# Graph layer on 8 cores: the last column search goes ahead of tile 0, the own nodes' scaling goes from VectorE to GpSimd

## The chip, the cores and the metric

The kernel runs on the 8 cores of one Trainium2 chip; each core computes 512 of the 4096 output rows, and no core talks to another. The metric is the device time in microseconds (us) of the slowest core. Five engines of a core are spoken of by the profile's short names: PE (TensorE), DVE (VectorE), ACT (ScalarE), POOL (GpSimd) and SP (SyncE, which here only issues plain transfers). Transfers run on 16 DMA engines per core.

## The reference

```python
h = jnp.maximum(_layernorm(x, axis=-1), 0.0)          # x: 4096 x 256
A = adj + jnp.eye(N)                                   # adj: 4096 x 4096 of 0 and 1, sparse
deg = A.sum(axis=1)
dinv = jnp.where(deg > 0, jax.lax.rsqrt(deg), 0.0)
A = A * dinv[:, None] * dinv[None, :]
R = h[:2048] @ weightr
D = h[2048:] @ weightd
out = leaky_relu(A @ jnp.concatenate([R, D]) + bias, 0.01)
result = x + out
```

## The kernel before, in words

A core owns 512 nodes (4 own tiles of 128). The other 3584 nodes stand in 28 tiles of 128, numbered t = 0 to 27, and seven chunks k = 0 to 6 of four tiles each. For every other node that any own node is joined to, the core needs the node's row of x and the node's degree, which is the sum of its whole row of adj. Rows of nodes that are joined to no own node are not fetched.

**Columns.** SP issues the own columns and then the seven chunks of 4 x 128 x 512 columns (L207, 1 MB each) into `adjT`. For a chunk, `find_needed(k)` on DVE (L360 to L363) takes the largest element of each row, and writes into `fetch` either the node's row number or a number out of bounds; it then counts `fetch_ready` up by four. PE sums all columns with a vector of ones (L597), which gives the own nodes' degrees.

**Gathers.** POOL's queue holds 28 gathers in a row: an indirect DMA for each tile (L243 for tiles 0 to 23, L247 for 24 to 26, L252 in three parts for 27) fetches the rows [x, adj] of the needed nodes into `slots`, a ring of 6. Gather t waits for `fetch_ready` of its tile and, from t = 6 on, for tile t - 6 to be done with its slot: `act_summed` (ACT) and `dve_taken` (DVE). Each gather is spread over the 16 DMA engines, and it counts as landed when all of them have finished their part of it.

**Tiles.** When tile t has landed, ACT sums 2176 of its 4096 columns (`sum_tile`, L266), and DVE (`take_tile`) makes the layer norm's statistics (L383), sums the other columns (L369) and writes the rectified row into `g` (L375). Pairs of tiles then get their scale: DVE inverts the degrees (`invert_pair`, L391 to L401), ACT takes the root, DVE refines it (`scales_of_pair`, L408 to L411), ACT scales `g` (L287), and PE multiplies it with `adjT` into `z_ps` (L606). The last four tiles go another way (`DIRECT`): their product with the weights is made early, and their scale is put on it at the very end.

**Own nodes.** After tile 4, DVE makes `own_in` and `own_inv` from the degrees (`own_degrees`); after tile 5 has been summed, ACT takes the root into `own_root` (L320, `OWN_ROOT_AT = 5`). After tile 6, DVE runs `scale_own` (L502 to L515): six small steps that depend on each other, four products of 128x128 into `dinv_diag`, four of 128x256 into `g_own` (named own_rows in the profile). PE waits for `dinv_diag` after tile 3 to spread it over all partitions (L622), and for `g_own` from tile 4 on (L628).

**Order.** Every engine's order is written out by hand, and each engine works strictly in that order. DVE's main loop is where the change is made:

```python
for k in range(MASKS_FIRST):          # 6: chunks 0 to 5
    find_needed(k)
    ...
for t in range(DIRECT[0]):            # tiles 0 to 23
    take_tile(t)
    if MASKS_FIRST + t < OTHER_CHUNKS:    # chunk 6, after tile 0
        find_needed(MASKS_FIRST + t)
    ...
    if t == SCALE_OWN_AT:             # 6
        scale_own()
```

Of the kernel before, what the change touches and what calls it, by code (L numbers as in the profile page):

```python
# [11 lines left out]
ALU = mybir.AluOpType  # L12
# [8 lines left out]
OWN_TILES = OWN // P  # L21
# [8 lines left out]
PAIRS = DIRECT[0] // 2  # L30
CHUNK = 4
OTHER_CHUNKS = OTHERS // CHUNK
MASKS_FIRST = 6
NORM_DIRECT_AFTER = 4
OWN_COLUMNS_AFTER = 1
OPEN_AT = 4
# [7 lines left out]
DEG_ROW_AT = 2  # L44
OWN_DEGREES_AT = 4
OWN_ROOT_AT = 5
SCALE_OWN_AT = 6
DINV_ROW_AT = 9
SPREAD_AFTER = 3
OWN_ADDS_AFTER = (4, 6, 16, 18)  # L50
# [6 lines left out]
FLOOR = 2.0 ** -100  # L57
# [7 lines left out]
def build_program():  # L65
    nc = bacc.Bacc("TRN2", target_bir_lowering=False, num_devices=CORES)
# [14 lines left out]
    with ExitStack() as ctx:  # L81
        def sb(name, shape, dt=F32):
            return ctx.enter_context(nc.sbuf_tensor(name, shape, dt))
# [4 lines left out]
        def sem(name):  # L88
            return ctx.enter_context(nc.semaphore(name))
# [4 lines left out]
        g_own = y_sb = sb("own_rows", [P, OWN_TILES, C])  # L94
# [6 lines left out]
        ident = sb("ident", [P, P])  # L101
# [21 lines left out]
        own_in = sb("own_in", [P, OWN_TILES, 2])  # L123
        own_inv = sb("own_inv", [P, OWN_TILES, 2])
        own_root = sb("own_root", [P, OWN_TILES, 2])
        own_fix = sb("own_fix", [P, OWN_TILES, 2])
        own_kept = sb("own_kept", [P, OWN_TILES])
        dinv_own = sb("dinv_own", [P, OWN_TILES])
        c_own = sb("c_own", [P, OWN_TILES])
        dinv_diag = sb("dinv_diag", [P, OWN_TILES, P])  # L130
# [15 lines left out]
        pool_step = sem("pool_step")  # L146
# [15 lines left out]
        deg_turned = sem("deg_turned")  # L162
        own_inverse_ready = sem("own_inverse_ready")
        own_rooted = sem("own_rooted")
        own_ready = sem("own_ready")
        dinv_diag_ready = sem("dinv_diag_ready")
        dinv_row_made = sem("dinv_row_made")
# [48 lines left out]
        @block.gpsimd  # L216
        def _(pool):
            nc.gpsimd.memset(ones[:], 1.0)
            nc.gpsimd.memset(last_sums[:, 0:1], 1.0)
            nc.gpsimd.memset(ident[:], 0.0).then_inc(pool_step, 1)  # L220
            pool.wait_ge(pool_step, 1)
            nc.gpsimd.affine_select(out=ident[:], in_=ident[:], compare_op=ALU.not_equal, fill=1.0, base=0,
                                    pattern=[[-1, P]], channel_multiplier=1)
            nc.gpsimd.iota(code[:, 0:DIRECT[0]], pattern=[[P, DIRECT[0]]], base=-NONE, channel_multiplier=1,
                           allow_small_or_imprecise_dtypes=True)
            nc.gpsimd.iota(code[:, DIRECT[0]:LAST], pattern=[[P, LAST - DIRECT[0]]], base=-NONE, channel_multiplier=1,
                           allow_small_or_imprecise_dtypes=True)
            nc.gpsimd.iota(code[:, LAST:], pattern=[[0, 1]], base=-NONE, channel_multiplier=1,
                           allow_small_or_imprecise_dtypes=True).then_inc(consts_ready, 1)
            for s in (3, 4, 5):  # L230
                nc.gpsimd.memset(slots[:, s, :], 0.0).then_inc(slot_cleared[s], 1)  # L231

            pool.wait_ge(columns_in[OPEN_AT], 16)
            for t in range(OTHERS):
                pool.wait_ge(fetch_ready, t + 1)
                if t < RING:
                    pool.wait_ge(slot_cleared[t], 1)
                else:
                    pool.wait_ge(dve_taken, t - RING + 1)
                    pool.wait_ge(act_summed, t - RING + 1)  # L240
                at = bass.IndirectOffsetOnAxis(ap=fetch[:, t:t + 1], axis=0)
                if t < DIRECT[0]:
                    nc.gpsimd.indirect_dma_start(  # L243
                        out=slots[:, t % RING, :], out_offset=None, in_=table[:, :], in_offset=at,
                        bounds_check=DIRECT[0] * P - 1, oob_is_err=False).then_inc(got[t % RING], 16)
                elif t < LAST:
                    nc.gpsimd.indirect_dma_start(  # L247
                        out=slots[:, t % RING, C:ROW], out_offset=None, in_=direct_rows[:, :], in_offset=at,
                        bounds_check=(LAST - DIRECT[0]) * P - 1, oob_is_err=False).then_inc(got[t % RING], 16)
                else:  # L250
                    for n, (a, b) in enumerate(LAST_PARTS):
                        nc.gpsimd.indirect_dma_start(  # L252
                            out=slots[:, t % RING, C + a:C + b], out_offset=None, in_=last_parts[n][:, :],
                            in_offset=at, bounds_check=P - 1, oob_is_err=False).then_inc(got_last[n], 16)

        @block.scalar
        def _(act):
# [88 lines left out]
        def _(dve):  # L346
            steps = [0]

            def mark(ins):
                ins.then_inc(dve_step, 1)  # L350
                steps[0] += 1
                return steps[0]

            def step(ins):
                dve.wait_ge(dve_step, mark(ins))

            def find_needed(k):
                s = slice(k * CHUNK, (k + 1) * CHUNK)
                dve.wait_ge(columns_in[k], 16)
                step(nc.vector.tensor_reduce(most[:, s], adjT[:, s, :], AX_X, ALU.max, apply_absolute_value=True))  # L360
                step(nc.vector.scalar_tensor_tensor(out=picked[:, s], in0=most[:, s], scalar=0.0, in1=code[:, s],
                                                    op0=ALU.is_gt, op1=ALU.mult))
                nc.vector.tensor_scalar(fetch[:, s], picked[:, s], float(NONE), None,  # L363
                                        ALU.add).then_inc(fetch_ready, CHUNK)
# [131 lines left out]
            def own_degrees():  # L496
                dve.wait_ge(deg_turned, 1)
                step(nc.vector.tensor_scalar(own_in[:, :, 0], deg_ps[:, 0:OWN_TILES], FLOOR, None, ALU.max))
                nc.vector.reciprocal(own_inv[:], own_in[:]).then_inc(own_inverse_ready, 1)
                step(nc.vector.tensor_scalar(own_kept[:], own_in[:, :, 0], FLOOR, None, ALU.is_gt))  # L500

            def scale_own():  # L502
                dve.wait_ge(own_rooted, 1)
                step(nc.vector.tensor_tensor(own_fix[:], own_root[:], own_root[:], ALU.mult))
                step(nc.vector.tensor_tensor(own_fix[:], own_fix[:], own_in[:], ALU.mult))
                step(nc.vector.tensor_scalar(own_fix[:], own_fix[:], -0.5, 1.5, ALU.mult, ALU.add))
                step(nc.vector.tensor_tensor(own_root[:], own_root[:], own_fix[:], ALU.mult))
                step(nc.vector.tensor_tensor(dinv_own[:], own_root[:, :, 0], own_kept[:], ALU.mult))
                step(nc.vector.tensor_tensor(c_own[:], dinv_own[:], own_root[:, :, 1], ALU.mult))
                for o in range(OWN_TILES):  # L510
                    nc.vector.tensor_scalar(dinv_diag[:, o, :], ident[:], dinv_own[:, o:o + 1], None,
                                            ALU.mult).then_inc(dinv_diag_ready, 1)
                for o in range(OWN_TILES):
                    nc.vector.tensor_scalar(g_own[:, o, :], g_own[:, o, :], c_own[:, o:o + 1], None,
                                            ALU.mult).then_inc(own_ready, 1)  # L515

            def take_z(half):
                dve.wait_ge(dinv_row_ready, 1)
# [16 lines left out]
            norm_own()  # L535
            dve.wait_ge(consts_ready, 1)
            add_self_loops()
            for k in range(MASKS_FIRST):
                find_needed(k)
                if k == NORM_DIRECT_AFTER:  # L540
                    norm_direct()

            for t in range(DIRECT[0]):
                take_tile(t)
                if MASKS_FIRST + t < OTHER_CHUNKS:
                    find_needed(MASKS_FIRST + t)
                v = t // 2
                if t % 2 == 0:
                    if 0 <= v - 1 <= LAGGING:
                        invert_pair(v - 1)  # L550
                else:
                    if 0 <= v - 1 <= LAGGING:
                        scales_of_pair(v - 1)
                    if v > LAGGING:
                        invert_pair(v)
                        scales_of_pair(v)
                if t == OWN_DEGREES_AT:
                    own_degrees()
                if t == SCALE_OWN_AT:
                    scale_own()  # L560
                if t == TAKE_FIRST_AT:
                    take_z(0)
                if 0 <= t - SCALE_COLUMNS_AT < len(DIRECT):
                    scale_columns(DIRECT[t - SCALE_COLUMNS_AT])
# [202 lines left out]
```

## Time and profile before

| what | us |
|---|---|
| median of 3 runs (lowest, highest) | 156.65 (156.59, 157.33) |
| the profiled execution | 157.48 |
| its span on the slowest core, core 2 | 155.7 |
| spans of the 8 cores | 152.2 to 155.7 |
| busy on core 2: PE / DVE / ACT / POOL | 110.6 / 112.8 / 86.5 / 48.0 |
| share of the span in the chain that ended last: DMA / DVE / ACT | 59% / 14% / 12% |

The profiled execution took 1.8 us more than the span of its slowest core, and 0.83 us more than the median. Times within the profile count from the first instruction of the core. A DMA share of 1.00 means that the 16 DMA engines were busy through the whole stretch; 0.50 may be half of them, or all of them half of the time.

### The profile page before, as it was taken

To read this page: it belongs to the slowest core of one execution; us is meant where nothing else is said; L and a number is where in the kernel's file an instruction comes from. 1 tells how busy PE (TensorE), PEld (TensorE's weight loads), DVE (VectorE), ACT (ScalarE), POOL (GpSimd) and SP (SyncE) were. 2 spreads that over 40 slices of the span, in tenths; PEclk is the share of its full clock that TensorE was granted. 3 is DMA by queue.
4 is the path that set the end of the run, shared out by engine and by line. 5 is a ranking of instruction groups with operands and counts; after the bars stand their busy time and mean duration, and the time that the engine had idled before them with its cause. 6 is when DMAs were issued, how large, how long until landed. Compare 5 with 4: busy or idle time off the path is not lost.

```text
span 155.7 us, 1261 instructions; the slowest of 8 cores (152.2 to 155.7 us)
## 1 busy us (share of the span) xinstructions
PE 110.6 (71%) x290; PEld 48.2 (31%) x290; DVE 112.8 (72%) x357; ACT 86.5 (56%) x120; POOL 48.0 (31%) x44
## 2 busy tenths in 40 slices
PE   0001999999932067477999549979999990699960
PEld 0000111111102032223565226344654430348740
DVE  0499988990899583999999157609989816698763
ACT  8994000000777482979997176860869545644730
POOL 8993000770116222206845220120260750000000
PEclk9999999999998558999999955999999998579999
DMA  4999999999999999986899999999999999953003
GB/s 101 278 293 335 333 343 354 339 356 317 333 345 345 336 313 336 344 308 215 311 286 304 309 349 327 371 340 340 344 344 350 323 357 314 341 224 148 12 0 135
DMA packets 6137, 45.74 MB, mean 294 GB/s; under 512 B 2236, under 2 KB 2237, under 8 KB 3063
## 3 DMA queue, kind: packets, MB, share of 16 engines
q0 software_dynamic: 4256, 35.18, 66.3%
q1 hardware_dynamic: 1874, 10.49, 20.9%
q14 instruction: 5, 0.04, 0.1%
q8 instruction: 2, 0.03, 0.1%
HBM read 71.83 MB, written 0.52 MB: 465 GB/s over the span
## 4 chain that ended last, share of the span: by engine, by line
DMA 59%; DVE 14%; ACT 12%; issue 6%; SPq 2%; PE 2%; POOL 1%; POOLq 0%; DVEq 0%
DMA slots<-table,fetch 32%; DMA adjT<-columns 14%; DMA slots<-last,fetch 14%; ACT slots L266 9%; ACT g L287 2%; DVE slots L369 2%; SPq L207 2%; DVE stats L383 1%; DVE g L375 1%; PE z_ps L606 1%; DVE own_rows L588 1%; DVE own_rows L591 1%; POOL slots L247 1%; DVE z_sb L526 1%; PE list_ps L663 1%
## 5 line engine op out<-in xcount | busy, mean ns | idle before, releaser
L266 ACT ACTIVATE slots<-slots 128x2176 f32<-128x2176 f32 (+4 forms) x30 | 55.4, 1845 | 45.4 <-DMA slots<-table,fetch 43.4
L606 PE MATMUL z_ps<-adjT,g 128*128 128x512 f32 x96 | 49.7, 663 | 20.4 <-ACT g L287 20.4
L243 POOL DMA_INDIRECT slots<-table,fetch x24 | 27.9, 1164 | 69.1 <-ACT slots L266 33.4
L597 PE MATMUL deg_ps<-adjT,ones 128*1 128x512 f32 x64 | 29.5, 624 | 14.8 <-DMA adjT<-columns 14.8
L369 DVE SCALAR_TENSOR_TENSOR slots<-slots 128x960 f32<-128x960 f32 (+4 forms) x30 | 33.1, 1106 | 0.8 <-DMA slots<-direct_rows,fetch 0.8
L606 PEld LDWEIGHTS z_ps<-adjT,g 128*128 128x128 f32 x96 | 19.6, 213 | 44.6 <-ACT g L287 24.5
L383 DVE BATCH_NORM_STATS2 stats<-slots 128x6 f32<-128x256 f32 x24 | 10.1, 422 | 17.6 <-DMA slots<-table,fetch 17.5
L597 PEld LDWEIGHTS deg_ps<-adjT,ones 128*1 128x1 f32 x64 | 5.5, 87 | 37.8 <-issue 37.8
L360 DVE TENSOR_REDUCE most<-adjT 128x4 f32<-128x2048 f32 x7 | 16.0, 2281 | 0.8 <-DMA adjT<-columns 0.6
L287 ACT ACTIVATE g<-g,c 128x256 f32<-128x256 f32 x24 | 10.8, 498 | 5.1 <-DVE c L411 5.1
L261 ACT ACTIVATE slots<-ones 128x4352 f32<-128x4352 f32 x3 | 11.2, 3812 | 0.0
L231 POOL MEMSET slots<- 128x4352 f32 x3 | 11.0, 3714 | 0.0
L279 ACT ACTIVATE root<-inverse 128x2 f32<-128x2 f32 (+1 forms) x16 | 3.1, 195 | 11.7 <-DVE inverse L394 7.7
L375 DVE TENSOR_SCALAR g<-slots,meanvar 128x256 f32<-128x256 f32 x24 | 8.5, 353 | 0.9
L628 PE MATMUL z_ps<-adjT,own_rows 128*128 128x512 f32 x16 | 7.5, 592 | 0.0
L247 POOL DMA_INDIRECT slots<-direct_rows,fetch x3 | 4.2, 1395 | 7.8 <-ACT slots L266 7.2
L492 DVE TENSOR_SCALAR own_rows<-xs,meanvar 128x256 f32<-128x256 f32 x4 | 6.2, 1598 | 0.0
L526 DVE TENSOR_TENSOR z_sb<-z_ps,dinv_row 128x512 f32<-128x512 f32 x4 | 2.7, 689 | 4.6 <-PE z_ps L606 4.5
L663 PE MATMUL list_ps<-w_sb,relu_turned 128*128 128x256 f32 x16 | 5.1, 448 | 1.0 <-ACT relu_turned L295 1.0
L266 ACT ACTIVATION_READ_ACCUMULATOR slots<-slots 128x1 f32 x30 | 5.6, 187 | 0.0
L485 DVE BATCH_NORM_STATS2 stats<-xs 128x6 f32<-128x256 f32 x4 | 1.4, 413 | 5.8 <-DMA xs<-x_own 5.8
L490 DVE TENSOR_SCALAR own_in<-meanvar 128x4 f32<-128x4 f32 x1 | 5.3, 5323 | 0.0
(81 smaller groups left out, 107.4 us busy)
## 6 DMA issues: line engine op xcount, KB each, us to landing
adjT<-columns SPq DMA_DIRECT2D x7, 1024.0 KB, 19.4
adjT<-own_columns SPq DMA_DIRECT2D x1, 1024.0 KB, 9.3
xs<-x_own SPq DMA_DIRECT2D x1, 512.0 KB, 5.0
direct<-x_direct SPq DMA_DIRECT2D x1, 512.0 KB, 6.5
w_sb<-weights SPq DMA_DIRECT2D x1, 512.0 KB
out<-own_rows SPq DMA_DIRECT2D x2, 256.0 KB, 2.0
slots<-table,fetch POOLq DMA_INDIRECT x24, 18.5
slots<-direct_rows,fetch POOLq DMA_INDIRECT x3, 20.9
```

Source lines behind the costliest of these rows:

```text
L231: nc.gpsimd.memset(slots[:, s, :], 0.0).then_inc(slot_cleared[s], 1)
L243: nc.gpsimd.indirect_dma_start(out=slots[:, t % RING, :], out_offset=None, in_=table[:, :], in_offset=at, bounds_check=DIRECT[0] * P - 1, ...
L261: nc.scalar.activation(slots[:, s, :], ones[:, 0:1].broadcast_to([P, ROW]), ACT.Copy, scale=0.0).then_inc(slot_cleared[s], 1)
L266: nc.scalar.activation(cols, cols, ACT.Copy, accum_out=total).then_inc(act_summed, 1)
L287: nc.scalar.activation(g[:, t % BUFS, :], g[:, t % BUFS, :], ACT.Copy, scale=c[:, t:t + 1]).then_inc(g_ready, 1)
L360: step(nc.vector.tensor_reduce(most[:, s], adjT[:, s, :], AX_X, ALU.max, apply_absolute_value=True))
L369: return mark(nc.vector.scalar_tensor_tensor(out=left, in0=left, scalar=0.0, in1=right, op0=ALU.add, op1=ALU.add, accum_out=total))
L375: return nc.vector.tensor_scalar(g[:, t % BUFS, :], x_rows(t), meanvar[:, t, 0:1], 0.0, ALU.subtract, ALU.max)
L383: read = mark(nc.vector.bn_stats(stats[:, t, :], x_rows(t)))
L597: ins = pe.matmul(colsum_ps, ones[:, 0:1], adjT[:, t, :], start=(first and t == t0), stop=(last and t == t1 - 1))
L606: ins = pe.matmul(z_ps[:, half, k, :], g[:, t % BUFS, k * P:(k + 1) * P], adjT[:, t, :], start=first, stop=last)
L628: pe.matmul(z_ps[:, o // OWN_HALF, k, :], g_own[:, o, k * P:(k + 1) * P], adjT[:, OTHERS + o, :], start=False, stop=False)
```

## The change

The search of chunk 6 goes ahead of tile 0. `scale_own` is written anew with the same operations on POOL, in POOL's queue after the issue of gather 11; `own_kept` gets a semaphore of its own, since POOL now reads what DVE wrote.

```diff
-MASKS_FIRST = 6
-SCALE_OWN_AT = 6
+SCALE_OWN_AFTER = 11
@@ POOL
+            def scale_own():
+                pool.wait_ge(own_rooted, 1)
+                step(nc.gpsimd.tensor_tensor(own_fix[:], own_root[:], own_root[:], ALU.mult))
+                step(nc.gpsimd.tensor_tensor(own_fix[:], own_fix[:], own_in[:], ALU.mult))
+                step(nc.gpsimd.tensor_scalar(own_fix[:], own_fix[:], -0.5, 1.5, ALU.mult, ALU.add))
+                step(nc.gpsimd.tensor_tensor(own_root[:], own_root[:], own_fix[:], ALU.mult))
+                pool.wait_ge(own_kept_ready, 1)
+                step(nc.gpsimd.tensor_tensor(dinv_own[:], own_root[:, :, 0], own_kept[:], ALU.mult))
+                step(nc.gpsimd.tensor_tensor(c_own[:], dinv_own[:], own_root[:, :, 1], ALU.mult))
+                for o in range(OWN_TILES):
+                    nc.gpsimd.tensor_scalar(dinv_diag[:, o, :], ident[:], dinv_own[:, o:o + 1], None,
+                                            ALU.mult).then_inc(dinv_diag_ready, 1)
+                for o in range(OWN_TILES):
+                    nc.gpsimd.tensor_scalar(g_own[:, o, :], g_own[:, o, :], c_own[:, o:o + 1], None,
+                                            ALU.mult).then_inc(own_ready, 1)
...
+                if t == SCALE_OWN_AFTER:
+                    scale_own()
@@ DVE
-            for k in range(MASKS_FIRST):
+            for k in range(OTHER_CHUNKS):
                 find_needed(k)
...
                 take_tile(t)
-                if MASKS_FIRST + t < OTHER_CHUNKS:
-                    find_needed(MASKS_FIRST + t)
...
-                if t == SCALE_OWN_AT:
-                    scale_own()
```

On DVE, at the end of the searches and tiles 0 and 1, this stands before (`most`, `picked` and `fetch` are a search, the rows from `stats<-slots` to `spread` a tile; got0 and got1 are the landings of tiles 0 and 1):

```order
L363 TENSOR_SCALAR fetch<-picked 128x4 [waits dve_step]
L383 BN_STATS stats<-slots 128x6 [waits got0]
L369 SCALAR_TENSOR_TENSOR slots,sum_dve<-slots 128x960
L386 BN_AGGR meanvar<-stats 128x2 [waits dve_step]
L375 TENSOR_SCALAR g<-slots,meanvar 128x256 [waits dve_step]
L379 TENSOR_SCALAR spread<-meanvar 128x1
L360 TENSOR_REDUCE most<-adjT 128x4 [waits columns_in6]
L361 SCALAR_TENSOR_TENSOR picked<-most,code 128x4 [waits dve_step]
L363 TENSOR_SCALAR fetch<-picked 128x4 [waits dve_step]
L383 BN_STATS stats<-slots 128x6 [waits got1]
```

and this now:

```order
L388 TENSOR_SCALAR fetch<-picked 128x4 [waits dve_step]
L385 TENSOR_REDUCE most<-adjT 128x4 [waits columns_in6]
L386 SCALAR_TENSOR_TENSOR picked<-most,code 128x4 [waits dve_step]
L388 TENSOR_SCALAR fetch<-picked 128x4 [waits dve_step]
L408 BN_STATS stats<-slots 128x6 [waits got0]
L394 SCALAR_TENSOR_TENSOR slots,sum_dve<-slots 128x960
L411 BN_AGGR meanvar<-stats 128x2 [waits dve_step]
L400 TENSOR_SCALAR g<-slots,meanvar 128x256 [waits dve_step]
L404 TENSOR_SCALAR spread<-meanvar 128x1
L408 BN_STATS stats<-slots 128x6 [waits got1]
```

The three rows of the search have changed places with tile 0, and tile 1 follows tile 0 directly.

On DVE between tile 6 and tile 7 (got1 is here the second filling of slot 1), before:

```order
L394 SCALAR_TENSOR_TENSOR inverse<-degree,inverse 128x2 [waits dve_step]
L504 TENSOR_TENSOR own_fix<-own_root 128x8 [waits own_rooted]
L505 TENSOR_TENSOR own_fix<-own_fix,own_in 128x8 [waits dve_step]
L506 TENSOR_SCALAR own_fix<-own_fix 128x8 [waits dve_step]
L507 TENSOR_TENSOR own_root<-own_root,own_fix 128x8 [waits dve_step]
L508 TENSOR_TENSOR dinv_own<-own_root,own_kept 128x4 [waits dve_step]
L509 TENSOR_TENSOR c_own<-dinv_own,own_root 128x4 [waits dve_step]
L511 TENSOR_SCALAR dinv_diag<-ident,dinv_own 128x128 [waits dve_step]
L511 TENSOR_SCALAR dinv_diag<-ident,dinv_own 128x128 x3
L514 TENSOR_SCALAR own_rows<-own_rows,c_own 128x256 x4
L383 BN_STATS stats<-slots 128x6 [waits got1]
```

and now, on POOL, between gathers 6 to 11 (the first row) and gathers 12 to 23 (the last):

```order
L266 DMA slots<-table,fetch 128x4352 [waits act_summed,dve_taken,fetch_ready] x6
L242 TENSOR_TENSOR own_fix<-own_root 128x8 [waits own_rooted]
L243 TENSOR_TENSOR own_fix<-own_fix,own_in 128x8 [waits pool_step]
L244 TENSOR_SCALAR own_fix<-own_fix 128x8 [waits pool_step]
L245 TENSOR_TENSOR own_root<-own_root,own_fix 128x8 [waits pool_step]
L247 TENSOR_TENSOR dinv_own<-own_root,own_kept 128x4 [waits own_kept_ready,pool_step]
L248 TENSOR_TENSOR c_own<-dinv_own,own_root 128x4 [waits pool_step]
L250 TENSOR_SCALAR dinv_diag<-ident,dinv_own 128x128 [waits pool_step]
L250 TENSOR_SCALAR dinv_diag<-ident,dinv_own 128x128 x3
L253 TENSOR_SCALAR own_rows<-own_rows,c_own 128x256 x4
L266 DMA slots<-table,fetch 128x4352 [waits act_summed,dve_taken,fetch_ready] x12
```

The fourteen instructions have left the place between tiles 6 and 7 on DVE, where tile 7 now follows the inversion of the pair, and stand on POOL ahead of gather 12.

## Rows read from the trace of the kernel before

**Rows 1.** Spans and granted TensorE clock of the cores.

```profile
core 2: 155.7 us, clock 0.921
...
core 6: 155.2 us, clock 0.929
core 7: 152.2 us, clock 0.944
```

**Rows 2.** Chain that ended last, pieces in order of time: start us, us, what.

```profile
75.80 18.21 DMA slots<-table,fetch
...
122.54 21.32 DMA slots<-last,fetch
```

**Rows 3.** Core 2 by stretches: us, PE, PEld, DVE, ACT, POOL busy, PEclk, DMA share, GB/s.

```profile
40.00:50.00 10.00, 5.32 (x18) 1.64 (x16) 9.51 (x26) 7.32 (x8) 3.38 (x3) 0.96 0.99 337
68.00:70.00 2.00, 1.03 (x3) 0.19 (x1) 1.93 (x8) 0.91 (x2) 0.00 (x0) 1.00 0.81 322
70.00:72.00 2.00, 1.14 (x3) 0.66 (x4) 1.93 (x7) 1.66 (x3) 1.35 (x1) 1.00 0.57 218
72.00:74.00 2.00, 2.00 (x6) 0.81 (x6) 1.86 (x8) 2.00 (x5) 1.10 (x2) 1.00 0.63 209
74.00:76.00 2.00, 2.00 (x9) 1.18 (x8) 1.90 (x10) 2.00 (x3) 1.47 (x2) 1.00 0.84 318
140.00:145.00 5.00, 5.00 (x25) 4.41 (x24) 4.17 (x18) 2.90 (x4) 0.00 (x0) 1.00 0.30 125
```

**Rows 4.** POOL in order of time, core 2: one early operation, then gathers 11 to 13.

```profile
1.36 0.28 POOL L222 TENSOR_SCALAR_AFFINE_SELECT ident<-ident 128x128 f32<-128x128 f32 x1 [0.24 <-POOL ident L220]
...
59.65 0.99 POOL L243 DMA_INDIRECT slots<-table,fetch  x1 [2.48 <-ACT slots L266]
64.90 0.99 POOL L243 DMA_INDIRECT slots<-table,fetch  x1 [4.27 <-ACT slots L266]
70.65 1.87 POOL L243 DMA_INDIRECT slots<-table,fetch  x1 [4.76 <-DVE spread L379]
```

**Rows 5.** DVE in order of time, core 2: tile 0, search 6, tile 1; scaling, tile 7.

```profile
39.33 0.43 DVE L383 BATCH_NORM_STATS2 stats<-slots 128x6 f32<-128x256 f32 x1 [3.59 <-DMA slots<-table,fetch]
...
41.28 2.27 DVE L360 TENSOR_REDUCE most<-adjT 128x4 f32<-128x2048 f32 x1
...
43.94 0.42 DVE L383 BATCH_NORM_STATS2 stats<-slots 128x6 f32<-128x256 f32 x1
...
64.66 0.16 DVE L504 TENSOR_TENSOR own_fix<-own_root 128x8 f32<-128x8 f32 x1
...
67.78 0.42 DVE L383 BATCH_NORM_STATS2 stats<-slots 128x6 f32<-128x256 f32 x1
68.11 1.14 DVE L369 SCALAR_TENSOR_TENSOR slots<-slots 128x960 f32<-128x960 f32 x1
```

**Rows 6.** ACT in order of time, core 2: tile 1, own root, tile 13.

```profile
42.05 2.02 ACT L266 ACTIVATE slots<-slots 128x2176 f32<-128x2176 f32 x1 [0.61 <-DMA slots<-table,fetch]
...
58.77 0.19 ACT L320 ACTIVATE own_root<-own_inv 128x8 f32<-128x8 f32 x1
...
83.03 2.02 ACT L266 ACTIVATE slots<-slots 128x2176 f32<-128x2176 f32 x1 [0.62 <-DMA slots<-table,fetch]
```

**Rows 7.** The seven column chunks, L207, core 2: issues, and time to landing.

```profile
L207 SPq DMA_DIRECT2D adjT<-columns x7: 471/672/738, 2.1 to 6.1; - x7
...
DMA to landing us min/median/max: 12.5/19.4/26.5
```

**Rows 8.** PE in order of time, core 2: the spread of `dinv_diag`.

```profile
68.01 1.02 PE L622 MATMUL list_ps<-dinv_diag,ones 128*128 128x512 f32 x2
```

**Rows 9.** Gathers L243, core 2: time from issue to landing.

```profile
DMA to landing us min/median/max: 11.9/18.5/22.9
```

**Rows 10.** Core 6 by stretches, columns as in rows 3.

```profile
72.00:74.00 2.00, 2.00 (x6) 0.89 (x5) 1.85 (x8) 2.00 (x5) 1.09 (x2) 1.00 0.07 26
```

**Rows 11.** Core 7 by stretches, columns as in rows 3.

```profile
70.00:72.00 2.00, 2.00 (x5) 0.99 (x6) 1.82 (x10) 2.00 (x2) 1.60 (x1) 1.00 0.34 139
```

More of the change, by code:

```diff
@@ L164, in build_program @@
         own_rooted = sem("own_rooted")
+        own_kept_ready = sem("own_kept_ready")
         own_ready = sem("own_ready")
@@ L231, in _, with step @@
                 nc.gpsimd.memset(slots[:, s, :], 0.0).then_inc(slot_cleared[s], 1)
+            steps = [1]
+            def step(ins):
+                ins.then_inc(pool_step, 1)
+                steps[0] += 1
+                pool.wait_ge(pool_step, steps[0])
+            def scale_own():
[13 more added lines that the diff above has]
+                                            ALU.mult).then_inc(own_ready, 1)
             pool.wait_ge(columns_in[OPEN_AT], 16)
@@ L499, in own_degrees @@
                 nc.vector.reciprocal(own_inv[:], own_in[:]).then_inc(own_inverse_ready, 1)
[L500 to L515, printed above, removed]
+                nc.vector.tensor_scalar(own_kept[:], own_in[:, :, 0], FLOOR, None, ALU.is_gt).then_inc(own_kept_ready, 1)
             def take_z(half):
```

## The prediction

> **What bounds the kernel now.** I read the spans of the cores first, to know whose time is the kernel's: core 2 is the slowest, core 6 close behind, core 7 the fastest by 3.5 us [rows 1]. Then the chain that ended last, which says what the end hangs on: most of core 2's is DMA, as the table above has it. Its late pieces are gathers that took 18.21 and 21.32 us from issue to landing, the last of them issued at 122.54 and landed at 143.86 [rows 2]. So a gather's landing comes long after its issue, and what stands between is the queue of earlier gathers on the DMA engines.
>
> Then the DMA share by stretches. From 40 to 50 us it is 0.99. From 68 to 76 us it falls to 0.81, 0.57, 0.63 and 0.84 [rows 3]: here the ring of slots was too slow to ask for more. The sum of what is missing is 2 x (0.19 + 0.43 + 0.37 + 0.16) = 2.3 us of all 16 engines. POOL's timeline names the cause: gather 12 starts at 64.90, gather 13 only at 70.65, released by tile 7 on DVE [rows 4]. And DVE was late with tile 7 since it made the own nodes' scaling first, from 64.66 to 67.78, and then went to tile 7 without any idle time, so that this tile had landed before [rows 5]. The change aims at this hole. The question is whether the hole costs time at the end.
>
> **It need not.** A gather has landed when all 16 engines have done their part. Gather 13 was issued at 70.65, in the middle of the hole, and ACT was still waiting for it until 83.03, so 12.4 us later [rows 4, 6]. A gather's time to landing is 11.9 us at the least [rows 9]: even in the hole none comes back quickly. An engine with an empty queue would have finished its part of gather 13 in a few us. So at least one engine carries a backlog through the hole, and 0.57 means that some engines ran dry while others did not. The one with the backlog decides when the last tile lands. That the loads differ shows at the end too: from 140 to 145 us only a share of 0.30 still works [rows 3].
>
> A second reason: the engines share a limit. With all at work the core moves 337 GB/s, 21.3 GB/s for each of 16 [rows 3]. In the tail, 125 GB/s with 0.30 x 16 = 4.8 engines busy is 26 GB/s for each [rows 3]. An estimate from these: in the hole the loaded engines run up to a fifth faster because the others rest. Filled, the hole gives the lightly loaded engines a lead, and the loaded ones lose that fifth there and get it back in the tail, once the others are done. The bytes that compete with a loaded engine are the same in number, early or late.
>
> **The change part by part.**
>
> *The search of chunk 6.* With the pause behind it it takes DVE from 41.28 to 43.94, 2.66 us, between tiles 0 and 1 [rows 5]. Ahead of tile 0, DVE idles 3.59 us, until 39.33 [rows 5]. The chunk is there by then: the last of the seven is issued at 6.1 and the longest landing takes 26.5, so 32.6 at the latest [rows 7], and the idle time begins at 35.74. The search fits, with 0.9 us to spare: cost 0 on core 2. If tile 0 came a little earlier, it would wait for what is left of 2.66 us, under a DMA share of 0.99. What it gives: tile 1 had landed by 42.05, when ACT began it, and DVE began at 43.94 [rows 5, 6], so DVE is 1.9 us sooner with it and gather 7 leaves sooner. The DMA engines are full then (0.99), so I take 0. The search itself is needed by gathers 24 to 27 alone, far later.
>
> *The scaling leaves DVE.* Fourteen instructions, 67.78 - 64.66 = 3.12 us [rows 5]. Tile 7 is taken 3.1 us sooner, and its release of gather 13 moves from 70.65 to some 67.5.
>
> *The scaling comes to POOL.* No row of this trace shows these operations there. From below: DVE's 3.12 us. The nearest row is the 128x128 select, 0.28 us, after a wait of 0.24 us for the operation before it [rows 4]. Six dependent steps at 0.28 + 0.24 are 3.1 us, four products of that shape 1.1, four of twice the width 2.2: together 6.4 us, which I take. From above: writing a gather's descriptors took 0.99 us for gather 12 and 1.87 for gather 13, which met a busy DVE [rows 4]; with that factor of 1.9 it is 12.2 us. No wait stands ahead of it: the root is made at 58.77 on ACT, and gather 11's issue ends at 60.64 [rows 4, 6]; both follow the same tile 5, so this order holds. Nor does PE wait: its spread of `dinv_diag` runs at 68.01, behind other products [rows 8], and the four diagonals would be ready about 60.64 + 3.1 + 1.1 = 64.8.
>
> Behind the section in POOL's queue stands gather 12. It could go at 64.90; now it starts no sooner than 60.64 + 6.4 = 67.0, 2.1 us later, and gather 13 follows at some 68.5, 2.1 us sooner than before. Later gathers move up by nearly 3 us. So the hole shrinks at its end, and its front may begin sooner, by the engines that finish gather 11's part early. No gather or byte is added.
>
> That DVE and GpSimd hinder each other shows in the 0.99 and 1.87 us above. The Trainium skill (SBUF — State Buffer, "SBUF: two separate sides") has a rule for it that speaks against this change: the two share one pair of ports, held for a whole instruction, and a GpSimd operation that meets a DVE operation with two SBUF inputs is blocked until it ends. By that rule the sums of columns with two inputs, 1.14 us each [rows 5], would lengthen the section by two of them, for tiles 6 and 7, to 8.7 us; the end would stay where the forecast has it.
>
> *The sum.* What the hole is worth lies between 0 (the backlog decides) and 2.3 us (its whole area counts), and less than nothing only if gather 12 comes too late, which is a rival below. The nearest row is gather 13's late landing, so I stay near 0 and take 0.2 us off: in single stretches the share was as low as 0.07 on core 6 [rows 10], where even the last engine must have been close to dry. Against the profiled execution: 157.48 - 0.2 = 157.3. That execution lies 0.83 above the median of the runs shown, so against the median 156.65 I forecast **156.4 us**.
>
> **The rivals.**
>
> *Faster: the hole was lost for good.* If the total that the DMA engines move sets the end, all of it comes back: 156.65 - 2.3 = 154.4 us; if POOL's delay of gather 12 eats half, 155.5. For it: cores 2 and 6 are the two slowest, and core 6 had the deepest hole. Against it: core 7 had a deep hole as well (0.34 from 70 to 72 us) and is the fastest [rows 1, 11]; and gather 13's 12.4 us. Chance 0.31.
>
> *Slower: POOL's section starves the ring.* One mechanism: gather 12 is queued behind the fourteen operations, and the engines have nothing but gathers up to 11. Gather 11, issued at 59.65, lands after 11.9 us at the soonest [rows 4, 9], so at 71.5. To be there in time gather 12 must start by 70.5, which leaves the section 70.5 - 60.64 = 9.9 us. Each us beyond that stops all the engines, the loaded one too. At my upper price of 12.2 us the kernel loses 2.3 us: 158.9 us. For it: the doubled descriptor times beside DVE. Against it: DVE idled before tile 6, just when the section starts. By the rule on the shared ports it stays 1.2 us short of this point. Chance 0.14.
>
> *The change does not do what it says.* POOL could be kept waiting for the root, or the search for its columns; the orders above exclude both. I give it no chance of its own; the time would be 156.7.
>
> **How the numbers follow.** A measurement of this kernel can tell about 0.5%, 0.8 us, from no change. The forecast, within 155.9 to 157.4, has 0.55; the faster rival 0.31, from 154.4 to 155.8; the slower one 0.14, from 157.5 to 158.9. The range takes in the forecast and reaches into both rivals until some 0.1 is left out on the fast side and 0.07 on the slow one: 154.9 to 157.9.
>
> **What would show it right or wrong.** Right: DVE's search of chunk 6 lies before 39 us and tile 1 follows tile 0; POOL's section takes 4 to 9 us from about 60.6; gather 12 starts later than before and gather 13 sooner; the share from 68 to 76 us rises; and yet the last gather lands within 0.8 us of 143.9. Wrong to the fast side: the share rises and the landings from tile 13 on move up by 1 us or more and stay so until the end. Wrong to the slow side: the section lasts over 9.9 us, with a new hole before 72 us that is deeper than the old one.

## The result: slower by 3.0%, and the profile after

The changed kernel takes 162.33 us (median of 10 runs, 160.69 to 164.65) against 157.1 us of the kernel before beside it (10 runs, 156.07 to 158.67); the ratio is 1.0304, 95% interval 1.0257 to 1.0351. The medians are of all runs; the ratio, here and below, leaves out those that fell into a slower state of the chip, which shows in some of the runs. The forecast was 156.4 us, the range up to 157.9. The slower rival came, GpSimd's section starves the ring, and by more than its 158.9 us.

The profiled execution took 162.45 us. The spans of three cores after the change, to be read beside [rows 1]:

```profile
core 2: 158.0 us, clock 0.902
...
core 5: 155.6 us, clock 0.931
core 6: 160.6 us, clock 0.915
```

Every core is longer, by 2.3 to 5.9 us; core 6 is now the slowest (155.2 before). The chain that ended last, as shares of the span by engine, now holds POOL, which had 1% before:

```profile
DMA 53%; ACT 12%; POOL 12%; DVE 7%; issue 7%; PE 3%; SPq 2%; POOLq 0%; DVEq 0%
```

POOL in order of time on core 6 (start us, us, engine, line, operation), gathers 11 to 13 with the section between:

```profile
62.07 0.99 POOL L266 DMA_INDIRECT slots<-table,fetch  x1 [3.36 <-ACT slots L291]
63.09 0.73 POOL L242 TENSOR_TENSOR own_fix<-own_root 128x8 f32<-128x8 f32 x1
...
65.03 0.20 POOL L248 TENSOR_TENSOR c_own<-dinv_own,own_root 128x4 f32<-128x4 f32 x1
65.33 3.32 POOL L250 TENSOR_SCALAR dinv_diag<-ident,dinv_own 128x128 f32<-128x128 f32 x4
68.63 5.63 POOL L253 TENSOR_SCALAR own_rows<-own_rows,c_own 128x256 f32<-128x256 f32 x4
74.42 1.76 POOL L266 DMA_INDIRECT slots<-table,fetch  x1 [0.16 <-issue]
76.49 1.00 POOL L266 DMA_INDIRECT slots<-table,fetch  x1 [0.30 <-issue]
```

The section lasts 63.09 to 74.26, 11.2 us (8.4 to 11.4 on the eight cores), not 6.4. Nothing holds gather 12 but the section: only 0.16 us of issue stands ahead of it. On core 6 of the kernel before, gather 12 stood here:

```profile
65.02 0.99 POOL L243 DMA_INDIRECT slots<-table,fetch  x1 [2.02 <-ACT slots L266]
```

So it is 9.4 us later. What the DMA engines do meanwhile shows in core 6 by stretches (columns as in rows 3; the last two are DMA share and GB/s):

```profile
66.00:68.00 2.00, 2.00 (x6) 0.76 (x4) 1.85 (x7) 1.71 (x3) 2.00 (x2) 1.00 0.70 291
68.00:70.00 2.00, 1.66 (x4) 0.30 (x2) 1.93 (x7) 1.85 (x1) 2.00 (x3) 1.00 0.24 95
70.00:72.00 2.00, 1.29 (x3) 0.68 (x4) 1.85 (x8) 2.00 (x5) 2.00 (x3) 1.00 0.08 35
72.00:74.00 2.00, 2.00 (x6) 0.94 (x5) 1.83 (x9) 2.00 (x5) 2.00 (x2) 1.00 0.06 26
74.00:76.00 2.00, 2.00 (x9) 1.02 (x8) 1.89 (x7) 2.00 (x4) 1.84 (x2) 1.00 0.07 22
76.00:80.00 4.00, 4.00 (x11) 1.86 (x10) 2.88 (x12) 2.79 (x6) 3.09 (x4) 1.00 0.52 118
```

The old hole of core 6 was at its deepest 0.07 for one stretch [rows 10]; now the share stays at 0.06 to 0.08 for three. DVE, ACT and PE are still busy there with tiles that have landed; their pause comes later, from 79.4 to 83.9 us on DVE, when the next tile, 12, has not. The last landing has moved from 143.47 to 148.85, 5.4 us, which is the whole lengthening of core 6. ACT's row of that last part:

```profile
148.85 1.27 ACT L291 ACTIVATE slots<-slots 128x1280 f32<-128x1280 f32 x1 [0.89 <-DMA slots<-last,fetch]
```

The other half of the change went as forecast. DVE in order of time on core 2, the search of chunk 6, tile 0 and tile 1, to be read beside [rows 5]:

```profile
35.83 2.28 DVE L385 TENSOR_REDUCE most<-adjT 128x4 f32<-128x2048 f32 x1
...
39.43 0.43 DVE L408 BATCH_NORM_STATS2 stats<-slots 128x6 f32<-128x256 f32 x1 [0.85 <-DMA slots<-table,fetch]
...
41.43 0.43 DVE L408 BATCH_NORM_STATS2 stats<-slots 128x6 f32<-128x256 f32 x1
```

The search fits ahead of tile 0 and 0.85 us are left over (forecast: 0.9); tile 1 starts at 41.43 instead of 43.94.

### The profile page after: what moved, and what is told of

Same layout as the page of the kernel before. It is cut to its first block, busy times and chain, and to the rows that moved or that the text cites. A ratio compares the mean times of both kernels' runs of the same rounds, so it can differ in the third digit from the quotient of the medians.

```text
span 160.6 us, 1261 instructions; the slowest of 8 cores (155.6 to 160.6 us)
## 1 busy us (share of the span) xinstructions
PE 113.5 (71%) x290; PEld 49.4 (31%) x290; DVE 111.2 (69%) x343; ACT 87.1 (54%) x120; POOL 56.3 (35%) x58
## 4 chain that ended last, share of the span: by engine, by line
DMA 53%; ACT 12%; POOL 12%; DVE 7%; issue 7%; PE 3%; SPq 2%; POOLq 0%; DVEq 0%
DMA slots<-table,fetch 27%; DMA adjT<-columns 14%; DMA slots<-last,fetch 13%; ACT slots L291 8%; POOL slots L266 5%; POOL own_rows L253 3%; ACT g L312 2%; PE z_ps L612 2%; SPq L207 2%; POOL dinv_diag L250 2%; DVE own_rows L594 1%; PE list_ps L669 1%; DVE own_rows L597 1%; POOL slots L270 1%; DVE z_sb L536 1%
## 5 line engine op out<-in xcount | busy, mean ns | idle before, releaser
L612 PE MATMUL z_ps<-adjT,g 128*128 128x512 f32 x96 | 51.3, 679 | 15.7 <-ACT g L312 15.6
L266 POOL DMA_INDIRECT slots<-table,fetch x24 | 25.6, 1066 | 65.3 <-ACT slots L291 37.5
L603 PE MATMUL deg_ps<-adjT,ones 128*1 128x512 f32 x64 | 28.9, 615 | 14.5 <-DMA adjT<-columns 14.5
L286 ACT ACTIVATE slots<-ones 128x4352 f32<-128x4352 f32 x3 | 11.2, 3812 | 0.0
L678 PE MATMUL y_ps<-direct,adjT 128*128 128x256 f32 x16 | 4.3, 388 | 3.0 <-DVE direct L487 3.0
L622 PE MATMUL deg_ps<-ones,deg_row 1*128 1x1 f32 x8 | 1.9, 350 | 5.7 <-ACT deg_row L342 5.7
```

The lines of the kernel that those rows point to most:

```text
L266: nc.gpsimd.indirect_dma_start(out=slots[:, t % RING, :], out_offset=None, in_=table[:, :], in_offset=at, bounds_check=DIRECT[0] * P - 1, ...
L286: nc.scalar.activation(slots[:, s, :], ones[:, 0:1].broadcast_to([P, ROW]), ACT.Copy, scale=0.0).then_inc(slot_cleared[s], 1)
L603: ins = pe.matmul(colsum_ps, ones[:, 0:1], adjT[:, t, :], start=(first and t == t0), stop=(last and t == t1 - 1))
L612: ins = pe.matmul(z_ps[:, half, k, :], g[:, t % BUFS, k * P:(k + 1) * P], adjT[:, t, :], start=first, stop=last)
```

## The experiments

Four theories stand behind the expectations. **S**: the section holds gather 12 back, and past some point the DMA engines run dry. **Q**: the earlier search is guilty. **B**: the most loaded DMA engine's backlog decides, so the hole of the kernel before costs nothing. **H**: every us of idle DMA share is lost.

**1. The search alone.**

```diff
-MASKS_FIRST = 6
+MASKS_FIRST = 7
```

> The search of chunk 6 ahead of tile 0, the scaling stays on DVE after tile 6. Theory S (the section on POOL holds back gather 12 and the DMA engines run dry): no change, ratio 0.995 to 1.005. Rival Q (the search delays tile 0 and with it gather 6, and the ring never catches up): slower by 1% or more, with DVE taking tile 0 after 41 us.

157.13 against 156.92 us, ratio 1.0015 (0.9979 to 1.0052). The search costs nothing and gives nothing; Q falls.

**2. The scaling on GpSimd alone** (the changed kernel with the search back behind tile 0).

```diff
-            for k in range(OTHER_CHUNKS):
+            for k in range(6):
                 find_needed(k)
...
                 take_tile(t)
+                if 6 + t < OTHER_CHUNKS:
+                    find_needed(6 + t)
```

> The scaling on POOL after gather 11, the search of chunk 6 stays after tile 0. Theory S: the whole loss of the change, ratio 1.025 to 1.036, with a section of 8 to 11 us on POOL and a DMA share under 0.3 around 70 us. Rival Q: under half of the loss, ratio below 1.015.

161.91 us, ratio 1.0351 (1.0295 to 1.0407). The whole loss is in the section.

**3. The scaling on DVE one tile sooner**, with the search ahead.

```diff
-SCALE_OWN_AT = 6
+SCALE_OWN_AT = 5
-MASKS_FIRST = 6
+MASKS_FIRST = 7
```

> The search ahead of tile 0, and the scaling on DVE, but after tile 5, where core 2 of the kernel before idled 2.5 us. Theory B (the backlog of the most loaded DMA engine decides, so the hole in the DMA share at 68 to 76 us was free): no change, ratio 0.995 to 1.004. Theory H (every us of idle DMA share is lost at the end): the hole of 1 to 6 us of idle share shrinks by more than half and the ratio is 0.985 to 0.994.

156.65 us, ratio 0.9999 (0.9965 to 1.0032). Nothing came back. That is what B expects, but it says little against H: the hole was to shrink by more than half, and the idle DMA time of the profiled execution (measured as in the table below) is 2.0 us, against 2.3 in the kernel before. Experiment 10 decides between the two.

**4. A longer hole, made on DVE** (the kernel before with one reduction behind the scaling).

```diff
+                nc.vector.tensor_reduce(z_sb[:, 0, 0:CHUNK], adjT[:, 0:CHUNK, :], AX_X, ALU.max, apply_absolute_value=True)
```

> The kernel before with one more reduction on DVE behind the scaling after tile 6, 2.3 us, whose result is not used. Theory B: up to 0.5 us slower, ratio 0.997 to 1.004, though the hole in the DMA share grows. Theory H: the hole grows by about 2 us and so does the time, ratio 1.008 to 1.016.

158.91 us, ratio 1.0135 (1.0085 to 1.0185): 2.1 us for 2.27 us of DVE time. Here B's expectation (up to 1.004) missed and H's came. So a larger hole does cost, also one that DVE makes. "The hole is free" holds for the hole that was there, not for a larger one.

**5. The four wide products back on DVE.** GpSimd keeps the small steps and `dinv_diag`.

```diff
@@ POOL, scale_own
-                for o in range(OWN_TILES):
-                    nc.gpsimd.tensor_scalar(g_own[:, o, :], g_own[:, o, :], c_own[:, o:o + 1], None,
-                                            ALU.mult).then_inc(own_ready, 1)
@@ DVE, after tile 6
+                    dve.wait_ge(pool_step, 7)
+                    for o in range(OWN_TILES):
+                        nc.vector.tensor_scalar(g_own[:, o, :], g_own[:, o, :], c_own[:, o:o + 1], None,
+                                                ALU.mult).then_inc(own_ready, 1)
```

> The change, but with the four products of 128x256 taken back to VectorE after its tile 6; GpSimd keeps the six small steps and the four products of 128x128. GpSimd's section falls from 8.4 to 11.4 us (the changed kernel's eight cores) to some 4.5 to 5.5, so gather 12 starts some 5 us sooner than in the changed kernel, near 66 to 69 us on core 6. Theory S (the section holds gather 12 back until the DMA engines run dry; below some point it costs nothing): ratio to the kernel before 0.995 to 1.01. If every us by which gather 12 is later than before were paid, short ones too: 1.01 to 1.02. If the loss does not hang on the section's length: 1.03.

156.84 us, ratio 1.0002 (0.997 to 1.0033). POOL on core 6, in order of time:

```profile
65.18 3.29 POOL L250 TENSOR_SCALAR dinv_diag<-ident,dinv_own 128x128 f32<-128x128 f32 x4
68.63 1.09 POOL L263 DMA_INDIRECT slots<-table,fetch  x1 [0.16 <-issue]
70.03 1.37 POOL L263 DMA_INDIRECT slots<-table,fetch  x1 [0.30 <-ACT slots L288]
```

Gather 12 is still 3.6 us later than in the kernel before, and that costs nothing: gather 13 follows at 70.03, where it stood at 70.77 before.

**6. All fourteen operations on GpSimd, but spread.**

```diff
@@ POOL, scale_own
-                for o in range(OWN_TILES):
-                    nc.gpsimd.tensor_scalar(g_own[:, o, :], g_own[:, o, :], c_own[:, o:o + 1], None,
-                                            ALU.mult).then_inc(own_ready, 1)
@@ POOL, behind a gather's issue
                 if t == SCALE_OWN_AFTER:
                     scale_own()
+                if 0 < t - SCALE_OWN_AFTER <= OWN_TILES:
+                    o = t - SCALE_OWN_AFTER - 1
+                    nc.gpsimd.tensor_scalar(g_own[:, o, :], g_own[:, o, :], c_own[:, o:o + 1], None,
+                                            ALU.mult).then_inc(own_ready, 1)
```

> The change, with all fourteen operations still on GpSimd, but only the small steps and the products of 128x128 between gathers 11 and 12; each product of 128x256 stands behind one of gathers 12 to 15. Theory S: the work on GpSimd is the same and only gather 12's start matters: near 66 to 69 us on core 6, ratio 0.995 to 1.015; the four products cost the next gathers 1 to 1.5 us each, less than the transfers before them take. If the loss comes from the amount of work on GpSimd, or from VectorE being hindered by it: 1.03, as in the changed kernel.

157.01 us, ratio 1.0027 (0.9992 to 1.0062). The same work on the same engine is harmless once it does not stand in a row ahead of one gather. Core 6 by stretches shows that even a deep hole may be free, if it is short enough:

```profile
68.00:70.00 2.00, 1.75 (x4) 0.30 (x2) 1.93 (x7) 1.77 (x1) 1.84 (x3) 1.00 0.14 56
70.00:72.00 2.00, 1.21 (x3) 0.68 (x4) 1.82 (x6) 1.91 (x5) 1.95 (x2) 1.00 0.07 26
72.00:74.00 2.00, 2.00 (x6) 0.86 (x5) 1.96 (x7) 2.00 (x5) 1.78 (x3) 1.00 0.88 244
```

**7. A longer section** (four more products of 128x256 behind it, which only gather 12 and, far later, `take_z` wait for).

```diff
+                for o in range(OWN_TILES):
+                    nc.gpsimd.tensor_scalar(z_sb[:, o // 2, 256 * (o % 2):256 * (o % 2) + C], xs[:, o, :], c_own[:, o:o + 1], None,
+                                            ALU.mult).then_inc(extra, 1)
...
             def take_z(half):
+                dve.wait_ge(extra, OWN_TILES)
```

> The changed kernel with four more products of 128x256 on GpSimd behind the section, which nothing waits for but gather 12 and, far later, VectorE's taking of the sums. The section lasts 3.7 to 5.6 us longer. Theory S: past the point where the engines are dry each us of section is a us of time: ratio to the kernel before 1.050 to 1.067. Rival that the loss comes from the own nodes' products being late for TensorE, or from another thing that these four do not touch: 1.03. Rival that a part of the pause is got back later: 1.035 to 1.048.

167.24 us, ratio 1.0636 (1.0571 to 1.0702). Gather 12 on core 6 starts at 79.48, 5.1 us later than in the changed kernel, and core 6's span is 5.0 us longer (165.6): past the point it is one to one.

**8. GpSimd's own price**, the eight products on POOL behind gather 5.

```diff
+                if t == RING:
...
+                        nc.gpsimd.tensor_scalar(z_sb[:, o // 2, 256 * (o % 2):256 * (o % 2) + P], ident[:], ones[:, 0:1],
+                                                None, ALU.mult).then_inc(extra, 1)
...
+                        nc.gpsimd.tensor_scalar(z_sb[:, o // 2, 256 * (o % 2):256 * (o % 2) + C], xs[:, o, :], ones[:, 0:1],
+                                                None, ALU.mult).then_inc(extra, 1)
```

> The kernel before, with four products of 128x128 and then four of 128x256 put on GpSimd behind gather 5, at about 35.5 us, where VectorE is idle until some 39.3. It measures GpSimd's own price of these shapes with VectorE idle. If the products of the changed kernel were dear because VectorE was in the way, these cost near the 0.28 and 0.56 us of the prediction; if GpSimd is slow by itself, 0.6 and 0.9 us each, the fastest that the changed kernel shows. Gather 6 starts as before, or up to 1 us later.

One profiled execution (157.73 us), so no ratio. The two lines on core 2, durations in ns as least/median/most:

```profile
L240 POOL TENSOR_SCALAR z_sb<-ident,ones x4: 594/596/627, 35.4 to 37.2; 128x128 f32<-128x128 f32 x4
...
L244 POOL TENSOR_SCALAR z_sb<-xs,ones x4: 920/925/1571, 37.9 to 41.2; 128x256 f32<-128x256 f32 x4
```

With DVE idle the shapes cost 0.60 and 0.92 us, so GpSimd takes this long by itself. The one product of 1.57 us met DVE's two-input sum, which ran from 39.33 to 40.47:

```profile
39.33 1.14 DVE L380 SCALAR_TENSOR_TENSOR slots<-slots 128x960 f32<-128x960 f32 x1
```

The third product was due at 39.7; from there to the sum's end are 0.7 us, and 0.92 + 0.7 is about the 1.57 measured. The product before it ran from 38.79 to 39.72, so 0.4 us beside the same sum, and neither was longer than alone.

**9. Two of the four wide products in the section**, the others behind gathers 12 and 13.

```diff
-                for o in range(OWN_TILES):
+                for o in range(2):
...
+                if 0 < t - SCALE_OWN_AFTER <= 2:
+                    o = t - SCALE_OWN_AFTER + 1
+                    nc.gpsimd.tensor_scalar(g_own[:, o, :], g_own[:, o, :], c_own[:, o:o + 1], None,
+                                            ALU.mult).then_inc(own_ready, 1)
```

> The changed kernel with two of the four products of 128x256 between gathers 11 and 12, and the other two behind gathers 12 and 13. The section is then about 8.5 us on core 6, between the 5.5 us of the run with none of them there (no loss) and the 11.2 us of the changed kernel (3%), and gather 12 starts there near 71.5 us. Theory S with the point of no cost at the 5.5 us that were seen free: 2 to 3 us lost, ratio 1.012 to 1.02. By the prediction's point, a section of 9.9 us: no loss, 0.997 to 1.005.

159.77 us, ratio 1.0148 (1.0097 to 1.0199). POOL on core 6:

```profile
62.76 0.24 POOL L242 TENSOR_TENSOR own_fix<-own_root 128x8 f32<-128x8 f32 x1
...
67.72 2.86 POOL L253 TENSOR_SCALAR own_rows<-own_rows,c_own 128x256 f32<-128x256 f32 x2
70.74 2.07 POOL L266 DMA_INDIRECT slots<-table,fetch  x1 [0.16 <-issue]
```

From the end of gather 11's issue to gather 12 it is 8.0 us now, and that costs 1.5%. The prediction's point of 9.9 us falls.

**10. No scaling at all**, the limit of what the change could give. This kernel's output lacks the own nodes' scale; the six small steps are gone.

```diff
-                if t == SCALE_OWN_AT:
-                    scale_own()
...
+            scale_own()
             for t in range(DIRECT[0]):
                 take_tile(t)
@@ scale_own
...
-                    nc.vector.tensor_scalar(dinv_diag[:, o, :], ident[:], dinv_own[:, o:o + 1], None,
+                    nc.vector.tensor_scalar(dinv_diag[:, o, :], ident[:], ones[:, 0:1], None,
...
-                    nc.vector.tensor_scalar(g_own[:, o, :], g_own[:, o, :], c_own[:, o:o + 1], None,
+                    nc.vector.tensor_scalar(g_own[:, o, :], g_own[:, o, :], ones[:, 0:1], None,
```

> The kernel before with the own nodes' scaling left out: the eight products multiply by one and stand on VectorE before tile 0, where it is idle, and the six small steps are gone, so that the output lacks the own nodes' scale. Gather 12 starts as before, and tile 7 and gather 13 come some 3 us sooner: the hole of the kernel before is as small as this change could ever make it. Theory B (the hole of before costs nothing): 0.995 to 1.003. Theory H (its 2.3 us of core 2 are lost): 0.982 to 0.988.

156.79 us, ratio 0.9979 (0.9944 to 1.0013): as B has it, H falls. Core 2 by stretches (DMA share is the last number but one):

```profile
70.00:72.00 2.00, 2.00 (x6) 0.82 (x5) 0.69 (x4) 0.28 (x1) 0.99 (x1) 1.00 1.06 366
72.00:74.00 2.00, 2.00 (x6) 0.95 (x5) 1.77 (x7) 2.00 (x4) 0.00 (x0) 1.00 1.07 361
...
140.00:145.00 5.00, 5.00 (x24) 4.34 (x23) 4.23 (x17) 3.00 (x6) 0.00 (x0) 1.00 0.07 29
```

The hole is filled: 1.06 and 1.07, by this measure a little over full, where the kernel before had 0.57 and 0.63 [rows 3]. In return the tail empties: from 140 to 145 the share is 0.07 instead of 0.30, and 0.07 x 16 is the work of about one engine. ACT's last two landings on this core:

```profile
136.64 1.49 ACT L266 ACTIVATE slots<-slots 128x1536 f32<-128x1536 f32 x1 [0.53 <-DMA slots<-direct_rows,fetch]
...
143.67 1.27 ACT L266 ACTIVATE slots<-slots 128x1280 f32<-128x1280 f32 x1 [0.53 <-DMA slots<-last,fetch]
```

The part before the last landed 5 us sooner (141.69 in the kernel before), the last one at 143.67 instead of 143.88. Most engines finish early, and the end stays. Other cores do gain in the profiled execution: core 6's span is 152.2 us instead of 155.2, core 7's 147.6 instead of 152.2; but core 2, the slowest, has 155.6 instead of 155.7, and it sets the kernel's time.

**The runs beside each other.** The section is read on core 6 from the end of gather 11's issue to gather 12. The idle DMA time is the sum of 2 x (1 - share) over the stretches of 2 us from 56 to 92 us, as a mean of the 8 cores (a share above 1 counts as negative). A gather's landing is recorded part by part, one part for each of the 16 DMA engines, without the engine's name; the table gives when the middle one (the median) and the last part of gather 12 were done on core 6.

| kernel | section, us | gather 12 issued, us | middle part, us | last part, us | idle DMA, us | span of core 6, us | ratio |
|---|---|---|---|---|---|---|---|
| no scaling (10) | none | 64.77 | 71.1 | 78.1 | 0.9 | 152.2 | 0.998 |
| before | none | 65.02 | 71.4 | 79.3 | 2.3 | 155.2 | 1 |
| wide products on DVE (5) | 5.2 | 68.63 | 74.7 | 79.1 | 1.8 | 153.9 | 1.000 |
| spread (6) | 5.4 | 68.91 | 75.4 | 79.0 | 2.8 | 154.9 | 1.003 |
| longer hole on DVE (4) | none | 64.64 | 70.7 | 77.9 | 4.1 | 155.2 | 1.014 |
| two wide products (9) | 8.0 | 70.74 | 77.6 | 79.2 | 4.4 | 157.9 | 1.015 |
| the change | 11.4 | 74.42 | 81.5 | 83.8 | 6.3 | 160.6 | 1.030 |
| longer section (7) | 16.2 | 79.48 | 85.7 | 87.5 | 11.3 | 165.6 | 1.064 |

Up to some 2.8 us of idle DMA time the ratio does not move. Experiment 4, whose hole lies behind gather 12, fits in by its idle time; there cores 1 and 2 are the ones that end last. From experiment 9 to experiment 7 the idle time grows by 6.9 us and the ratio by 0.049, 7.7 us: about one to one. On core 6 the point lies between sections of 5.4 and 8.0 us; at one to one the losses of its span in the last three rows (2.7, 5.4 and 10.4 us) put it at 5.3, 6.0 and 5.8. On the eight cores of the changed kernel the section less the lengthening of the span is 4.0 to 7.9 us, 5.9 in the mean.

## Why the prediction was wrong

- **The search: right.** Cost 0, gain 0 (experiment 1).
- **The scaling leaves DVE: right**, and worth nothing for the kernel even at the limit (experiment 10). The hole of the kernel before was free on core 2, for the reason given: with the hole filled, the middle part of the last gather is done there at 135.2 us instead of 137.7, but the last part at 143.65 instead of 143.86. The faster rival, a hole lost for good, falls for the kernel; on cores 6 and 7, which gained 3.0 and 4.6 us, it was right. So the prediction's argument from core 7, the fastest in spite of a deep hole, did not hold: without the hole it is faster still. In the changed kernel gather 13 did not go sooner, as forecast, but later (73.74 on core 2, 70.65 before), since POOL was not there yet.
- **"The section costs 6.4 us": wrong, the mis-sized term.** The six small steps were priced at 3.1 us and took 2.2 (63.09 to 65.33); the first of them, 0.73 us instead of the 0.24 of experiment 9, met DVE's sum that ran from 62.62 to 63.76, so they take some 1.8 us alone. The eight products were priced at 0.28 and 0.56 us each, 3.3 together, from the 128x128 select on POOL. Unhindered they take 0.60 and 0.92 us (experiment 8), 6.1 together; 8.95 were measured on core 6. The other 2.9 us come beside DVE: the lines of the section have singles well above these prices (least/median/most in ns):

```profile
L253 POOL TENSOR_SCALAR own_rows<-own_rows,c_own x4: 926/1416/1928, 68.6 to 73.3; 128x256 f32<-128x256 f32 x4
...
L250 POOL TENSOR_SCALAR dinv_diag<-ident,dinv_own x4: 601/620/1523, 65.3 to 68.0; 128x128 f32<-128x128 f32 x4
```

  DVE's sums with two inputs ran from 65.85, 68.68 and 71.42, 1.13 to 1.14 us each; three waits of about 1 us each make the 2.9 us. The rule quoted from the Trainium skill (SBUF — State Buffer, "SBUF: two separate sides"), that a GpSimd operation which meets such an operation is blocked until it ends, agrees with these products and with the third wide one of experiment 8. Not all fits it: the second wide one of that run started before the sum and ended within it, and neither of the two was delayed. The prediction let two sums meet the section by that rule; it was longer than thought and met four, for 3.4 us together. But the collisions only added to a base that was too low: 1.8 + 6.1 = 7.9 us with no collision at all are about the 8.0 us of experiment 9, which cost 1.5%.
- **"Until 9.9 us the section is free": wrong.** It costs from some 6 us on (5.3 to 6.0 on core 6). The point was made from a gather's shortest time to landing, 11.9 us [rows 9]. That is when the last engine has finished its part. The others finish far sooner: gather 11 was issued at 62.07 on core 6, its middle part was done at 68.4, its last at 75.9, and from 68 to 70 the share was down to 0.24. From 70 to 76 us some 0.07 x 16, about one engine's work, went on: the most loaded engine was not stopped before its backlog ended, as the rival had it.

  What the pause takes is the lead of the other engines. In the kernel before the middle part of gather 12 is done 7.9 us ahead of the last one; with sections of 5.2, 5.4 and 8.0 us the last part comes as before, near 79 us, but the lead is down to 4.4, 3.6 and 1.6 us; with 11.4 us all parts are late, the last by 4.6 us. So a loss can begin before any landing of gather 12 is late, and the last part, from which the point was made, does not show it. The tail of core 6 does not show it either: in the last 6 us before the last landing the share is 0.46 before and 0.44 now. Which engine each part belongs to is not recorded, and no experiment changed the loads of the engines, so that the lead is what a short pause uses up is read from these times and not proved.
- **The slower rival: right that the section starves the ring, too small, and with the wrong engine stopped.** At 12.2 us of section it gave 158.9 us. By the points of experiments 9 and 7 alone, 5.3 and 5.8 us, the changed kernel's 11.4 us on core 6 are 6.1 and 5.6 us too many; its span grew by 5.4. The bound from above (12.2 us) held the sections of all eight cores, so the cause of the miss is that the middle was taken from one unlike row, and the point from the last of 16 engines that aren't alike.
- **PE's wait: right, but by luck.** The four diagonals were forecast 3.2 us ahead of their use; the section made them so late that this margin was gone. Other products held PE until then, and its spread of `dinv_diag` waited 0.17 us only:

```profile
68.70 1.13 PE L628 MATMUL list_ps<-dinv_diag,ones 128*128 128x512 f32 x2 [0.17 <-POOL dinv_diag L250]
```

## What to carry to other kernels

Work put on the engine that issues the transfers is priced by the issue it delays, not by that engine's idle time: place it in pieces between issues (experiment 6: 0.3%, not to be told from nothing) and not as one block ahead of an issue (3%). A free hole says nothing of a bigger one: ask how long most of the DMA engines have work, not when the last part of a gather lands. And filling a hole helps only if the core that ends last is held by it; here cores 6 and 7 became shorter without any gain for the kernel (experiment 10).

## What was unexpected of the hardware

A product with one scalar for each partition takes GpSimd 0.60 us for 128x128 and 0.92 us for 128x256 with nobody in its way, so 0.32 us for 128 more columns, while the select of 128x128 took 0.28 to 0.29 us altogether; a price taken from another operation of the same shape was too low by half. The small steps cost less than priced: 0.20 us, one each 0.28 us, although each waits for the one before.

The collision goes the other way as well, and was there to be seen at the start of the kernel. POOL's three memsets of slots and DVE's first scaling step on core 6:

```profile
1.88 11.04 POOL L231 MEMSET slots<- 128x4352 f32 x3
```

```profile
7.33 5.63 DVE L515 TENSOR_SCALAR own_in<-meanvar 128x4 f32<-128x4 f32 x1
```

An operation of four columns, 0.17 us elsewhere, starts at 7.33 and ends at 12.96, when the memsets do (12.92): it lasted through the rest of the second memset and the whole third. On all eight cores, before and after the change, it starts between 5.9 and 7.8 us and ends within 0.03 us of 12.95, so its end hangs on the memsets and not on its start. No run here moved the memsets, so this is read from the times alone.
